# Register loads of the expert blocks in fives, and another table of the order of the steps

### Which function is being tuned?

```python
logits = x @ W_router.T
rw, sel = jax.lax.top_k(jax.nn.softmax(logits), 2)
combine = zeros((T, E)).at[arange(T)[:, None], sel].add(rw)
shared_out = (silu_and_mul(x @ Ws_gate_up, 704) @ Ws_down) * sigmoid(x @ W_sgate.T)
h = silu_and_mul(einsum('th,ehi->eti', x, We_gate_up), 176)
sparse_out = einsum('eth,te->th', einsum('eti,eih->eth', h, We_down), combine)
return shared_out + sparse_out
...
x = layernorm(x + L0_attn(x)); x = layernorm(x + L0_ffn(x))
x = layernorm(x + L1_attn(x)); x = layernorm(x + L1_ffn(x))
```

### What does the change do?

The table ORDER is replaced: the same steps in another order, with other PSUM tiles. On TensorE and on SyncE the registers with the offsets of the expert blocks are loaded at the first block of each group of five, five at a time, where they were loaded at the first block of each batch, fifteen at a time.

```diff
@@ ORDER @@
-    cen split cen split cen split bias proj:a2 split split pg:a0 proj:a2 rot rot wsum pg:a0 proj:a1 tqk:a0 tqk:a2
-    kv:b0 rot sc:a1 sc:a0 sc:a2 split split split proj:a0 ret:b1 tqk:a2 wsum vr:b0 sc:a1 kv:a2 rot proj:a0 sc:a2 sc:a1
-    tqk:b1 wsum kv:a1 rot rx:b0 yg yh ret:a0 sc:a1 sc:a2 ret:b1 gsum:b0 vr:a0 wo0:b0 quant proj:a0 rx:a0 vr:b0 yg
...
-    tx1:b0 split split qk:a2 qk:a0 pv dn:a1 se:a2 se:a0 pv:b0 se:a2 ln1 tx1:a0 split pv se:a1 pv se:a0 se:a2 qk:a1 pv
-    se:a0 se:a1 pv:b1 split split split se:a2 pv se:a0 tq:a1 tq:a2 mx:a1 mx:a0 mx:a2 mx:a1 pv pv ya:b0 ya:b1 tq:a2
...
-    rk:b0 split pv:b1 se:a2 pv su:a1 sx rb:b0 se:a2 pv se:a0 se:a2 pv se:a0 se:a1 sh sh su:a2 su:a1 pv:b0 bx:a0 bx:b1
-    se:a2 bi pv se:a0 sh sh su:a1 pv pv bx:a0 bu:a2 bx:b0 bu:b1 ya:a2 bx:a1 ya:b0 sh ty:a0 ya:a2 bt:b0 ty:b1 ya:a1
-    wo2:a0 wo2:a2 bu:a1 bx:a0 bu:b1 bt:b0 bu:a2 ty:a1 ty:a0 ln2 ln2 bd:b1 bx:b0 bt:a2 bi sd:a1 tx2:a2 tx2:a0 wo2:b0
-    wo2:a1 bu:a0 ln2 ln2 bt:b1 rt:a1 sd:b0 bx:a2 bu:b1 rc sd:a0 rt:b1 bd:b0 bt:a1 bd:a2 bt:b0 bd:a0 rk:b1 tx2:a2
-    tx2:a1 bx:b0 rc bd:a0 bu:a2 bt:a0 bx:a1 bx:b0 bu:b1 bt:a2 bd:a0 rt:b0 bx:a1 rt:b1 bd:a0 rc bu:a2 bt:b0 bd:a1 rc
-    su:a0 rk:b1 rk:a2 su:a1 bu:a0 rk:b0 sd:b1 sx sx sx sh bx:a1 sx bt:a2 bd:a0 rb:b1 su:a1 bi bu:b0 bt:a0 bx:a2 bu:b1
-    sh sh su:a1 bd:a2 bx:b1 bu:b0 bx:a2 bx:a1 bi su:a0 bt:b1 bu:a1 bt:b0 sh bu:a2 bi su:a0 bd:a1 bt:b1 bd:a2 bd:b0
...
-    bu:b0 bt:a2 bx:a1 bu:a0 ln3 ln3 bd:b1 bt:a2 bu:b0 bi bd:a0 bt:a1 bd:a2 bt:a0 fin bd:b0 bx:b1 bx:a2 bd:a0 os bu:a1
-    bt:b0 bd:a0 bu:a2 bt:a0 bu:b1 bd:b0 bt:a0 bd:a2 bt:a1 bd:a0 bd:b0 ln3 fin ln3 os os sd:b1 sd:b0 sd:b1 fin os sd:b0
-    fin os ln3 fin ln3 fin ln3 ln3
+    cen split cen split cen split bias proj:a2 split split pg:a1 proj:a2 rot rot wsum pg:a2 proj:a0 tqk:b0 tqk:a2
+    kv:b1 rot sc:a1 sc:a0 sc:a2 split split split proj:a0 ret:b0 tqk:b1 wsum vr:a0 sc:a2 kv:a1 rot proj:a0 sc:a2 sc:a1
+    tqk:b0 wsum kv:a1 rx:b1 yg yh ret:a0 sc:a1 sc:a2 ret:b1 gsum:b0 quant vr:b0 wo0:a0 rot vr:b1 quant quant proj:a1
...
+    split split pv qk:a2 qk:a0 dn:b0 ln1 se:a1 se:a2 pv:b1 se:a1 split tx1:b0 pv se:a0 pv se:a1 se:a2 split pv se:a0
+    qk:a1 se:a0 split split pv:b0 pv se:a2 se:a0 tq:a1 tq:a2 mx:a0 mx:a2 mx:a1 mx:a0 pv pv ya:b1 ya:b0 mx:a0 ty:a1
...
+    se:a2 rk:a1 rk:b0 sx sx split su:a0 split pv se:a2 rb:b0 pv se:a0 se:a1 sh sh su:a2 se:a1 su:a0 pv:b0 se:a1 pv
+    bx:a2 bx:b1 se:a0 bi sh su:a1 pv pv bx:b1 bu:a2 ya:a0 ya:b1 sh bu:a1 bt:b0 bx:b1 bx:a2 ty:a1 ty:a0 ya:b0 ya:b1
+    bu:a2 bx:a0 bt:a1 bu:b0 bt:a2 wo2:a0 wo2:b0 ty:a0 ty:b1 ln2 sh ln2 bu:a1 bd:b0 tx2:a2 wo2:a0 bx:b1 bx:b0 wo2:a1
+    bu:a2 tx2:b1 ln2 bd:b0 bx:a1 bt:a0 bt:a2 ln2 rt:b0 rc sd:b1 bu:a2 tx2:a1 bx:b0 sd:a0 rt:a2 rc sd:a1 rk:a2 tx2:a0
+    bd:b1 bd:b0 bi bu:b1 bt:a0 bu:b0 bd:a2 bt:b1 bt:a0 rt:a1 bd:a2 bd:b0 bx:a1 bx:a2 rc bu:a0 rt:b0 bt:b1 su:a2 rk:a0
+    sx sx rc bu:b0 su:a1 bt:b1 sd:a0 sh rk:b1 sx rk:b0 sx bx:a2 rb:a0 bd:a1 bd:b1 su:a1 bu:a2 bt:b1 bx:b0 bu:a0 sh sh
+    bi su:a1 bd:b0 bt:b1 bd:a2 bx:a0 sh bu:b0 bt:a1 bx:a2 bx:b1 su:a0 bu:a2 bx:a1 bu:b0 bt:b1 bd:a0 bt:a2 bi bi bd:a1
...
+    bu:b0 bt:a0 bx:a2 bu:a1 bd:b0 bt:a0 bd:a2 bx:a1 bu:b0 bt:a2 bi bd:a0 bd:a1 bx:a0 bx:b0 bu:a2 bt:b1 bd:a1 bu:a0
+    bt:a1 bu:b1 bd:a2 bt:a0 bd:b0 bt:a2 bd:b1 bd:b0 fin ln3 fin ln3 ln3 os os sd:a0 sd:a2 sd:a1 fin os fin os sd:a1
+    ln3 ln3 fin fin ln3 ln3
...
@@ -541,9 +541,10 @@
                 b = a // BB
                 if a % BB == 0:
                     sp.wait_ge(tabled, 2 * b + 1)
-                    regs = [sp.alloc_register(f"row{b}_{j}") for j in range(BB)]
-                    sp.load(regs, blk_r[0:1, b, 0:BB])
-                    rows = [sp.snap(reg, donate=True, min_val=0, max_val=(NB * SLOTS - 1) * P) for reg in regs]
+                regs = [sp.alloc_register(f"row{j}") for j in range(a, e)]
+                sp.load(regs, blk_r[0:1, b, a % BB:a % BB + GROUP])
+                rows = [sp.snap(reg, donate=True, min_val=0, max_val=(NB * SLOTS - 1) * P) for reg in regs]
+                if a % BB == 0:
                     for t in range(b * TB, b * TB + TB):
                         sp.wait_ge(sent[t], 32)
                 if g >= 2:
@@ -551,7 +552,7 @@
                 for j in range(a, e):
                     if j >= 2 * GROUP:
                         sp.wait_ge(pe_done, PLACE[("bx", j - 2 * GROUP)][3])
-                    sp.dma_start(XB[:, j % (2 * GROUP), :], expert_in[bass.ds(rows[j % BB], P), :]).then_inc(block_in_slot[j % (2 * GROUP)], 16)
+                    sp.dma_start(XB[:, j % (2 * GROUP), :], expert_in[bass.ds(rows[j - a], P), :]).then_inc(block_in_slot[j % (2 * GROUP)], 16)
             sp.wait_ge(pe_done, PLACE[("ya", NB - 1, TB - 1)][3])
             for b in range(NB):
                 for i in range(4):
@@ -895,12 +896,12 @@
                     j = step[1]
                     if j == 0:
                         wait(rest_cut, len(PIECES))
-                    if j % BB == 0:
+                    if j % GROUP == 0:
                         b = j // BB
                         wait(tabled, 2 * b + 2)
-                        regs = [pe.alloc_register(f"weights{b}_{i}") for i in range(BB)]
-                        pe.load(regs, blk_u[0:1, b, 0:BB])
-                        for i in range(BB):
+                        regs = [pe.alloc_register(f"weights{j + i}") for i in range(GROUP)]
+                        pe.load(regs, blk_u[0:1, b, j % BB:j % BB + GROUP])
+                        for i in range(GROUP):
                             offset[j + i] = pe.snap(regs[i], donate=True, min_val=0, max_val=(NE - 1) * REC)
                     up = [[of_expert(P, c, j, k * 2 * FE, 2 * FE) for c in range(2)] for k in range(KD)]
                     down[j] = [[of_expert(rows, c, j, KD * 2 * FE + k * D, D) for c in range(2)]
```

More of the change, by code:

```diff
@@ L97 @@
 ORDER = """
-    cen split cen split cen split bias proj:a2 split split pg:a0 proj:a2 rot rot wsum pg:a0 proj:a1 tqk:a0 tqk:a2
-    kv:b0 rot sc:a1 sc:a0 sc:a2 split split split proj:a0 ret:b1 tqk:a2 wsum vr:b0 sc:a1 kv:a2 rot proj:a0 sc:a2 sc:a1
-    tqk:b1 wsum kv:a1 rot rx:b0 yg yh ret:a0 sc:a1 sc:a2 ret:b1 gsum:b0 vr:a0 wo0:b0 quant proj:a0 rx:a0 vr:b0 yg
-    quant quant proj:a1 ret:b1 tqk:a1 vr:a0 rot kv:a2 rx:b0 rot yg ln0 yh proj:a1 rx:a2 yg yh kv:b1 tqk:b0 rot sc:a0
-    sc:a1 sc:a0 sc:a1 wo0:a2 yh tx0:b0 ret:a0 wo0:b1 ln0 tqk:a1 tqk:b0 vr:a0 wo0:b1 kv:a2 tx0:b0 ln0 ln0 sc:a0 sc:a1
@@ L103 @@
[L103 to L107, removed]
@@ L108 @@
-    mx:a1 split up:a2 tm:b1 cut se:a1 se:a2 up:a0 se:a2 cut se:a1 pv:b0 se:a0 dn:a2 split split pv pv se:a1 ln1 se:a0
-    se:a2 dn:b1 pv tx1:a0 dn:a1 split ln1 ln1 se:a2 se:a0 split pv:b1 se:a2 qk:a1 tx1:b0 pv pv se:a2 se:a1 se:a0
-    tx1:b0 split split qk:a2 qk:a0 pv dn:a1 se:a2 se:a0 pv:b0 se:a2 ln1 tx1:a0 split pv se:a1 pv se:a0 se:a2 qk:a1 pv
-    se:a0 se:a1 pv:b1 split split split se:a2 pv se:a0 tq:a1 tq:a2 mx:a1 mx:a0 mx:a2 mx:a1 pv pv ya:b0 ya:b1 tq:a2
-    mx:a1 mx:a2 ty:b1 mx:a0 tq:a1 mx:a2 mx:a1 mx:a2 mx:a1 ya:b1 ty:a0 mx:a1 mx:a0 ya:b1 mx:a2 mx:a0 mx:a1 wo2:a2 mx:a0
@@ L113 @@
-    mx:a1 tm:b1 tm:a2 mx:a0 mx:a2 mx:a1 mx:a2 wo2:b0 ty:a1 ty:b1 tm:a0 ln2 tm:b0 ln2 wo2:a0 tx2:a2 tx2:b0 se:a1 se:a0
-    ln2 wo2:b1 se:a2 se:a1 rt:a0 tx2:b0 ln2 pv:b1 se:a0 rt:a1 pv se:a1 tx2:a2 rc rt:b0 rc pv se:a0 se:a1 pv su:a2
-    se:a0 se:a1 pv:b1 rk:a0 sh se:a1 rk:a2 rc sx pv se:a1 pv se:a1 se:a0 rt:b0 rc su:a2 sx pv se:a1 se:a0 rk:a1 sx
-    rk:b0 split pv:b1 se:a2 pv su:a1 sx rb:b0 se:a2 pv se:a0 se:a2 pv se:a0 se:a1 sh sh su:a2 su:a1 pv:b0 bx:a0 bx:b1
-    se:a2 bi pv se:a0 sh sh su:a1 pv pv bx:a0 bu:a2 bx:b0 bu:b1 ya:a2 bx:a1 ya:b0 sh ty:a0 ya:a2 bt:b0 ty:b1 ya:a1
@@ L123 @@
-    bx:b1 bx:a1 bt:a0 bu:a2 bt:b0 bu:b1 bd:a0 bd:a1 bx:b1 bt:a2 bd:b0 bu:a1 bx:b1 bu:a0 bt:a2 bx:a1 bt:b0 bd:b1 os
-    bu:a0 bx:a2 bx:b0 sh os os bt:b1 bd:a1 bd:a0 fin bu:b0 bx:a2 bu:a0 bt:a1 bx:b1 bt:b0 bu:a2 bx:a0 fin sh bd:a1
-    bu:b0 bt:a2 bx:a1 bu:a0 ln3 ln3 bd:b1 bt:a2 bu:b0 bi bd:a0 bt:a1 bd:a2 bt:a0 fin bd:b0 bx:b1 bx:a2 bd:a0 os bu:a1
-    bt:b0 bd:a0 bu:a2 bt:a0 bu:b1 bd:b0 bt:a0 bd:a2 bt:a1 bd:a0 bd:b0 ln3 fin ln3 os os sd:b1 sd:b0 sd:b1 fin os sd:b0
-    fin os ln3 fin ln3 fin ln3 ln3
+    cen split cen split cen split bias proj:a2 split split pg:a1 proj:a2 rot rot wsum pg:a2 proj:a0 tqk:b0 tqk:a2
@@ new lines @@
+    kv:b1 rot sc:a1 sc:a0 sc:a2 split split split proj:a0 ret:b0 tqk:b1 wsum vr:a0 sc:a2 kv:a1 rot proj:a0 sc:a2 sc:a1
+    tqk:b0 wsum kv:a1 rx:b1 yg yh ret:a0 sc:a1 sc:a2 ret:b1 gsum:b0 quant vr:b0 wo0:a0 rot vr:b1 quant quant proj:a1
+    rx:b1 yg proj:a2 ret:a0 yh tqk:b1 vr:a0 rot ln0 kv:b1 rot rx:b0 yg yh proj:a2 tqk:b1 rx:a0 kv:b0 yg sc:a1 sc:a2
+    rot tqk:b1 sc:a0 sc:a1 wo0:a2 wo0:a0 yh ret:b0 tqk:a2 vr:b1 ln0 ln0 kv:a1 sc:a0 sc:a2 wo0:b0 ret:b1 rx:a0 yg ln0
+    tx0:a1 sc:a2 yh tx0:b0 tx0:a0 ret:b1 sc:a1 tx0:a2 vr:b0 vr:a0 wo0:a1 up:a2 up:a1 bias cut up:a0 rx:b1 cut up:a2
@@ new lines @@
```

(24 more changed lines are left out.)

### Where does the old version spend its time?

One profiled execution on the slowest core, in us unless ns is written; L12 is line 12 of the kernel. 1 busy time (PEld: TensorE's weight loads), 2 busy tenths in 40 slices (PEclk: granted clock), 3 DMA queues, 4 the chain that ended last, 5 costly groups with the idle time before them and its releaser, 6 DMA issues.

```text
span 389.7 us, 7487 instructions
## 1 busy us (share of the span) xinstructions
PE 330.7 (85%) x2700; PEld 194.0 (50%) x2700; DVE 303.3 (78%) x775; ACT 219.1 (56%) x464; POOL 178.4 (46%) x218
## 2 busy tenths in 40 slices
PE   0898788898997798998779788888999998999990
PEld 0355656745674343542445532234776544566660
DVE  3689498867979984863799898768999998769645
ACT  4398945665283259998630478665426343566500
POOL 3469588656420035623200046753314572467744
PEclk9999999999999999999996899999999999999996
DMA  7999999401010011433100000234001225252252
GB/s 234 322 305 212 229 243 241 164 0 48 1 48 2 0 56 54 128 125 101 56 2 0 0 3 16 74 102 114 16 16 54 83 84 165 81 154 78 95 161 83
DMA packets 25976, 38.48 MB, mean 99 GB/s; under 512 B 2258, under 2 KB 21266, under 8 KB 25938
## 3 DMA queue, kind: packets, MB, share of 16 engines
q1 hardware_dynamic: 23732, 31.93, 30.4%
q0 software_dynamic: 2208, 6.07, 4.3%
HBM read 30.88 MB, written 17.49 MB: 124 GB/s over the span
## 4 chain that ended last, share of the span: by engine, by line
PE 45%; DVE 26%; ACT 10%; POOL 10%; issue 6%; DMA 1%; POOLq 0%; SPq 0%; DVEq 0%; ACTq 0%
DVE arena_mixers L1351 9%; PE psum_a L623 7%; PE psum_a L875 5%; PE psum_a L915 4%; PE psum_b L623 4%; PE psum_a L929 4%; POOL arena_mixers L1531 3%; PE psum_b L915 2%; PE psum_b L837 2%; PE psum_a L766 2%; PE psum_b L929 2%; PE psum_a L777 2%; POOL ln_rstd L1560 1%; DVE arena_ffn L1324 1%; ACT arena_mixers L982 1%
## 5 line engine op out<-in xcount | busy, mean ns | idle before, releaser
L1560 POOL TENSOR_TENSOR ln_rstd<-ln_mean_var,minus_half 128x1 f32<-128x1 f32 x32 | 20.4, 638 | 61.9 <-DVE ln_mean_var L1185 61.9
L623 PE MATMUL psum_a<-cut_weights,x_transposed 128*128 128x512 f16 (+1 forms) x210 | 36.9, 323 | 12.5 <-DVE cut_weights L1194 11.3
L1351 DVE TENSOR_REDUCE arena_mixers<-psum_a 128x2 f16<-128x768 f32 (+3 forms) x44 | 46.9, 1123 | 0.5 <-PE psum_a L811 0.5
L1549 POOL DMA_INDIRECT expert_out<-block_out,arena_ffn x30 | 29.3, 976 | 30.1 <-ACT block_out L1129 25.0
L1080 ACT ACTIVATE arena_mixers<-psum_a 128x1024 f32<-128x1024 f32 (+2 forms) x48 | 40.1, 886 | 3.4 <-PE psum_a L827 3.1
L1577 POOL TENSOR_SCALAR_AFFINE_SELECT arena_mixers<-arena_mixers 128x256 f32<-128x256 f32 (+1 forms) x48 | 24.8, 529 | 25.4 <-ACT arena_mixers L1080 25.2
L875 PE MATMUL psum_a<-x_transposed,cut_weights 128*128 128x512 f16 (+1 forms) x144 | 32.9, 380 | 0.3 <-DVE arena_ffn L1433 0.2
L1565 POOL TENSOR_TENSOR arena_ffn<-arena_ffn 128x512 f16<-128x512 f32 (+1 forms) x12 | 14.1, 1189 | 40.9 <-ACT arena_ffn L1052 40.9
L623 PEld LDWEIGHTS psum_a<-cut_weights,x_transposed 128*128 128x128 f16 x210 | 19.3, 100 | 26.9 <-DVE cut_weights L1194 11.9
L1194 DVE SCALAR_TENSOR_TENSOR cut_weights<-stage,cut_weights 128x1024 f16<-128x1024 f32 (+3 forms) x21 | 24.2, 1174 | 4.7 <-ACT cut_weights L951 4.6
L837 PE MATMUL psum_b<-arena_mixers 128*32 128x512 f32 (+3 forms) x256 | 23.3, 444 | 2.9 <-POOL arena_mixers L1577 2.9
(11 more groups left out here) (263 smaller groups left out, 849.5 us busy)
## 6 DMA issues: line engine op xcount, KB each, us to landing
expert_in<-in_row_init SPq DMA_DIRECT2D x1, 10140.0 KB, 50.6
stage<-in_wexp SPq DMA_DIRECT2D x9, 512.0 KB, 3.6
arena_ffn<-expert_in SPq DMA_DIRECT2D x30, 130.0 KB, 2.3
stage<-in_wsh SPq DMA_DIRECT2D x5, 437.0 KB, 11.0
arena_mixers<-expert_out SPq DMA_DIRECT2D x16, 128.0 KB, 2.5
arena_ffn<-in_w SPq DMA_DIRECT2D x1, 1408.0 KB, 8.6
stage<-in_xT SPq DMA_DIRECT2D x2, 512.0 KB, 4.2
stage<-in_wqkvg SPq DMA_DIRECT2D x2, 512.0 KB, 5.5
```

The lines of the kernel that those rows point to most:

```text
L623: ins = mm(dst, lhs[k][a], rhs(k, b, col), start=(k == 0 and a == 0 and b == 0), stop=(bias_at is None and k == n - 1 and a == 1))
L1351: v.tensor_reduce(ST[:, i, 0, h0:h0 + n_h, 48].rearrange("p (h s) -> p s h", s=2), by_row_tile(ps, n_h)[:, :, :, 0:(i + 1) * P], AX.X, ALU ...
L1549: g_.indirect_dma_start(expert_out[:, :], bass.IndirectOffsetOnAxis(ap=blk_to[:, j:j + 1], axis=0), OB[:, j % 4, :], None).then_inc(return ...
L1560: g_.tensor_tensor(rstd[:, r:r + 1], mv[:, r, 1:2], half[:, 0:1], ALU.pow).then_inc(ln_rstd[layer], 1)
```

### How long did it take before?

| what | value |
|---|---|
| time, median of 3 (lowest to highest) | 391.95 us (390.95 to 392.94) |
| the profiled execution's own time | 391.39 us |
| its span in the profile | 389.7 us |
| TensorE (PE) busy | 330.7 us, 85% |
| VectorE (DVE) busy | 303.3 us, 78% |
| ScalarE (ACT) busy | 219.1 us, 56% |
| GpSimd (POOL) busy | 178.4 us, 46% |
| mean granted TensorE clock | 0.978 |
| chain that ended last | PE 45%, DVE 26%, ACT 10%, POOL 10%, issue 6% |

### What did the forecast say?

No single engine bounds the whole; VectorE limits the second batch's row maxima, TensorE the expert stretch. Register loads about zero, order 2.4 us won: 391.95 - 2.4 = 389.5 us, range 383.5 to 395.5 us.

### Did it help?

The kernel now needs 1.1% more time.

The changed kernel takes 395.49 us (median of 19 runs, 393.55 to 398.41), the kernel before 392.94 us in as many runs. The ratio is 1.0108, 95% interval 1.0081 to 1.0136: slower by about 1.1%. The profiled execution took 394.46 us, its span is 392.7 us, 3.0 us more than before, at a mean granted clock of 0.985 against 0.978.

The account below looks back on a forecast made before the run.

Parts of the forecast that it names:

- the gain from the order: Across the kernel, the new step order was to win a sixth of the 14 us of idle time, 2.4 us.
- the price of the later loads: Four more loads of five in the TensorE-limited expert stretch: near 0.2 us each, 0.8 us together.
- idle time of three stretches as room: Idle time open to the order: 7 us at 110-160 us, 3 on VectorE at 200-240, 4.5 among experts; about 14.
- the register loads as nothing in sum: Saving ahead of the first block against four later loads: about zero, within 0.9 us either way.
- few hand-overs change: Most neighbours in the table move by a few places, so only a sixth of the room, 2.4 us, was taken.
- The saving ahead of the first block: TensorE's 1.29 us stall before the first up-product, with five registers loaded, was to fall to 0.43 us, 0.86 less.
- the loads of no account: SyncE's register loads only feed transfers that are mostly ahead; no separate time was put on them.
- The first part of the table: Before the experts, room for the order: 7 us from 110 to 160 us, 3 us on VectorE from 200 to 240.
- the tail: At the end, four last shared products, 8.71 us on the chain, stay behind the last expert block; it should hold.
- The other side: Expert stretch: load stalls 0.9 us plus two 1.29 us hand-overs, 2.6, give 395.4 us; slower by over 0.5%: chance 0.26.

### Why was the prediction wrong?

**The step that failed is the gain from the order, with the price of the later loads as a second.** I took the idle time of three stretches as room, 14 us, and put a sixth of it, 2.4 us, down as won, without naming a wait that the new order removes; and I put the register loads down as nothing in sum. The main cause of the measured outcome is the opposite: behind step 383, where the expert blocks are worked on and TensorE is the limit, the new order and the loads of five make TensorE wait more, 6.5 us and not 3.2. From the first up-product to the last down-product TensorE took 102.5 us before and 106.9 us after. With the first 383 steps of the table put back to the old order the changed kernel was no faster, at a ratio of 1.0129 (1.0065 to 1.0193) to the kernel before, and still took 107.1 us there.

**The order.** With loads of fifteen the stretch took 104.6 us in the whole new table, and 104.8 us with only its steps from 383 on new, so the order behind step 383 makes some 2.2 us of the 4.4, at the full granted clock in all of these. I had argued that few hand-overs change because most neighbours in the table move by a few places. But the few places decide which operations of VectorE run beside GpSimd, and such an operation can take much longer than alone (it is held up). In the changed kernel two waits of TensorE, 1.23 and 0.85 us, follow operations of VectorE held up in that way. VectorE around 279 and 322 us, then GpSimd:

```profile
...
278.69 1.70 DVE L1292 TENSOR_SCALAR residual<-z,ln_mean_var,ln_rstd 128x256 f32<-128x256 f32 x2
...
322.15 2.33 DVE L1449 TENSOR_TENSOR arena_ffn<-arena_ffn 128x5 f32<-128x5 f32 x1
...
```
```profile
...
278.75 1.14 POOL L1545 TENSOR_TENSOR arena_ffn<-arena_ffn 64x512 f16<-64x512 f32 x1
...
322.18 2.27 POOL L1545 TENSOR_TENSOR arena_ffn<-arena_ffn 128x512 f16<-128x512 f32 x2
...
```

The first row is a pair of normalisations, of which one took 1.35 us and the other 0.43, where one alone takes 0.41 us; the second row is an operation of five columns that ends 0.03 us after the two GpSimd operations beside it and took 2.33 us. The kernel before runs the same one in 0.16 us:

```profile
...
319.58 0.16 DVE L1448 TENSOR_TENSOR arena_ffn<-arena_ffn 128x5 f32<-128x5 f32 x1
...
```

It has such a hold on two later operations of the same group, 1.02 and 1.08 us where one alone takes 0.17, followed by a wait of TensorE of 1.65 us; first VectorE, then TensorE:

```profile
...
320.59 1.02 DVE L1453 TENSOR_TENSOR arena_ffn<-arena_ffn,constants 128x5 f32<-128x5 f32 x1
321.64 1.08 DVE L1454 TENSOR_TENSOR arena_ffn<-arena_ffn 128x5 uint32<-128x5 f32 x1
...
```
```profile
...
324.14 0.93 PE L929 MATMUL psum_a<-cut_weights,stage 128*128 x6 [1.65 <-DVE stage L1459]
...
```

So the two waits alone, 2.1 us, nearly replace one of 1.65 us that is gone. With the new table and loads of fifteen there are four such waits, 1.23, 0.57, 0.86 and 0.90 us; the 0.57 and the 0.90 us follow these two operations of VectorE, which take 0.17 and 0.41 us where nothing holds them:

```profile
...
316.79 1.12 DVE L1400 TENSOR_TENSOR rank_tile<-expert_picks,rank_tile 128x16 f32<-128x16 f32 x1
...
359.58 1.87 DVE L1181 TENSOR_TENSOR z<-arena_mixers,residual 128x256 f32<-128x256 f32 x1
...
```

That is 3.6 us against 1.65, or 1.9 us more, near the 2.1 and 2.3 us by which the stretch is longer. What the new table changes is how many of these holds end in a wait of the limiting engine.

**The loads.** I expected later loads of five near 0.2 us each and the sum of the loads about zero, within 0.9 us. The saving ahead of the first block was as forecast (0.98 us against 0.86). The later loads were mis-sized: 0.64, 0.82, 0.77 and 0.56 us in the changed kernel (the 0.77 us stand behind an operation of VectorE in the profile, but without the load, in the new table with loads of fifteen, TensorE does not wait there), and 0.81, 1.00 and 0.96 us with the loads alone in the old table. Either way the loads cost 1.8 us more than they save.

I read their price from a wrong row. The up-product at 318.41 us in the kernel before, which waited 0.41 us for the block table, belongs to block 12, not to the first block of the second batch: its PSUM tile was last used by the step that makes that table, and it waits until the table is read out of it. The second load of fifteen is ahead of block 15, and there TensorE shows no idle time at all:

```profile
...
330.54 1.06 PE L915 MATMUL psum_a<-cut_weights,stage 128*128 x6
...
```

Ahead of block 15 the loads of five show none either, while ahead of blocks 5, 20 and 25 they do in both tables. What hides a load in one place and not in another stays open. In the stretch the loads of five cost 106.9 - 104.6 = 2.3 us with the new table. That is not their net price: 1.0 us comes back ahead of the first block. On SyncE I had called the loads of no account, as the transfers are mostly ahead. But the first fetch of rows starts 1.11 us after VectorE has written the table of rows with loads of five, and 1.95 us after it with loads of fifteen; with the new table and loads of fifteen TensorE waited 1.42 us for the rows of the first block. In time, the loads of five alone with the old table gave 1.0029 (0.9988 to 1.0069), and the new table without them 1.0145 (1.0070 to 1.0221), no faster than with them.

**The first part of the table.** I gave it the larger share of the room. In the changed kernel it is neither the gain that I forecast nor the loss: there the first row maxima of attention came 2.4 us late, three normalisations beside a memset of GpSimd being one reason, but moving that memset shortened the three from 2.72 to 1.05 us and left the time at a ratio of 1.0117. The lateness is gone by the last row maxima, at 218.4 us against 218.2 us before.

**The end.** That the tail holds was right in size, 18.9 us against 18.4 us, though its chain moved from the shared products to GpSimd's scatters.

**The other side.** The way to a slower time that I named, stalls of TensorE at the loads of five and two hand-overs of about 1.3 us in the stretch where TensorE is the limit, 395.4 us, is close in kind to what happened, and I gave it too little weight. That its time meets the measured 395.49 us is partly luck: it starts from 391.95 us, where 19 runs of the kernel before gave 392.94; the loads cost 1.8 us and not 0.9, and of the waits for VectorE one of 1.65 us went away.

**What stays open.** The two things that act among the expert blocks, each alone with the old first part, came out at 1.0023 (0.9985 to 1.0060) for the new order and 1.0029 (0.9988 to 1.0069) for the loads, together at 1.0129 (1.0065 to 1.0193). Such intervals neither confirm nor rule out that the two add up; executions also differ in their granted clock. Among those with a mean clock of 0.985 or more the kernel before took 389.2 us (median of 14), the loads alone 391.3 us (3), the new order from step 383 on alone 392.4 us (6), both together 394.6 us (2) and the changed kernel 394.2 us (4): 2.1 and 3.1 us more alone, 5.4 and 5.0 together, so there the two do add up. These are few executions, and the bound was chosen after they were seen; the split of the loss between order and loads rests mainly on the traces, on lengths that repeat within 0.3 us.

A new first part before the old expert blocks is slow (1.0055 with steps 0 to 109 new, 1.0076 with 200 to 382, 1.0198 with all 383), and that is explained only in part. With steps 200 to 382 or with all 383 steps new, GpSimd among the expert blocks waited 2.26 and 2.31 us for rows that are read back, VectorE then waited for GpSimd and was held for 1.37 and 1.36 us in one operation, and TensorE waited 1.63 and 1.68 us behind it. In the kernel before, GpSimd waits 0.27 us there, and though the same operation takes 1.06 us, TensorE does not wait: which holds hurt depends not on the order there alone. The lower granted clock, 0.97 among the expert blocks with all 383 steps new, is another part. It was not tried to move the held operations of VectorE among the expert blocks, so that they cause the waits is read from the traces and not shown by a change.

### What carries over to other kernels?

Idle time in a stretch is not room for a new order unless the wait that ends last in it can be named and the new order removes it; where one engine is 96% busy, a reshuffle more easily adds waits than removes them. Price a register load in the instruction stream of the limiting engine by one that nothing hides: here one load of fifteen cost 1.29 us once, and later loads of five 0.6 to 1.0 us each where they showed. And make sure, by counting, that the row is the instruction you mean: the row from which the cheap load was read was another block's. A local delay that three traces show alike may still be off the path: take it out and look at the end before calling it the cause.

### What did the runs show of the hardware?

An operation of VectorE beside one of GpSimd can be held until that one ends, even a very small one: five columns took 2.33 us beside two GpSimd operations of 2.27 us together, and 0.16 us alone. The Trainium skill's page "SBUF — State Buffer", section "🔬 SBUF: two separate sides", says that VectorE in a two-port mode, or with two inputs in SBUF against a GpSimd operation that reads SBUF, and GpSimd share one pair of ports by an exclusive lock, which whichever starts first holds for its whole instruction while the other is blocked. The traces agree that it is a block and not a slowing: the held operation ends 0.03 us after GpSimd's at 322 us, and with the memset moved away 1.7 us of hold are gone. They differ in one thing: there the hold lasted over two GpSimd operations in a row, though the record of the VectorE operation starts 0.03 us ahead of the first.

A load of registers from SBUF can hold up its engine. On TensorE 1.28 to 1.32 us of idle time stood ahead of the first use with fifteen, 0.31 us with five, while ahead of block 15 neither showed any; on SyncE the time from the table's last write to the first fetch was 1.95 us with fifteen and 1.11 us with five.

The granted clock of single executions moved the time as much as this change. With steps 0 to 109 alone in the new order four runs at a mean clock of 0.990 to 0.994 took 390.1 to 390.4 us, seven at 0.965 to 0.976 took 393.3 to 395.6 us, and one at 0.961 took 397.9 us. The clock row of the page shows where half the clock was granted; first of that kernel, then of the kernel with the whole first half new, with the busy row of TensorE above it.

```profile
...
PEclk9999999999999999999999999999999999999996
...
```
```profile
...
PE   0888879898897998998788899968999979999990
...
PEclk9998998999999699999998999989999998998997
...
```

In the second, digits of 9 for the clock give way to 6 or 8 in slices where TensorE is itself shown 8 or 9 tenths busy (part of that busy time is the lower clock's own: with the loads of five alone, the six products of one expert block took 1.96 us at a clock of 0.50, where those of others took 1.06 us at 1.00). Among the expert blocks both of its stretches at half the clock begin soon after a wait of TensorE, of 1.66 and 1.68 us. But the kernel before has a wait of 1.65 us there with the full clock behind it, so what sets these stretches off stays open; whoever compares orders of one kernel should compare lengths of a stretch at full clock, as well as times.
